# The last key batch's lower halves: all four tiles on GpSimd, in a new order

### What does this kernel compute?

```python
def softmax_kernel(data, P, is_query):
    dd = jnp.einsum('bhnd,md->bhnm', dn * data, P)
    diag = (jnp.sum(data * data, axis=-1) * 0.5 * dn * dn)[..., None]
    mx = jnp.max(dd, axis=-1, keepdims=True) if is_query else jnp.max(dd)
    return ratio * (jnp.exp(dd - diag - mx) + EPS)
...
kp = softmax_kernel(k, P, is_query=False)
k_cumsum = kp.sum(axis=-2)
ctx = jnp.einsum('bhnm,bhne->bhme', kp, v)
```

### What does the change do?

GpSimd subtracts for all four tiles of the last key batch, in the order 0, 1, 2, 3. Tile 0 stands ahead of `square_lower(0, 0)`, tiles 1 to 3 stand between `square_lower(0, 0)` and `square_lower(0, 1)`. VectorE's `key_lower` is gone, with its semaphore, and the waits count on one semaphore.

```diff
@@ SyncE, turn_hi
-                        sp.wait_ge(s_kl, 4 * B - 2)
-                        sp.wait_ge(s_kl2, 2)
+                        sp.wait_ge(s_kl, 4 * B)
@@ GpSimd, opening
             def opening():
+                key_lower(LAST, 0)
+                square_lower(0, 0)
                 key_lower(LAST, 1)
-                square_lower(0, 0)
+                key_lower(LAST, 2)
+                key_lower(LAST, 3)
                 square_lower(0, 1)
-                key_lower(LAST, 0)
                 square_lower(0, 2)
                 weight_float(0, 0)
@@ TensorE
             def last_lowers():
                 pe.wait_ge(s_kh, 4 * B)
                 pe.wait_ge(s_xl, B)
-                pe.wait_ge(s_kl, 4 * B - 2)
-                pe.wait_ge(s_kl2, 2)
+                pe.wait_ge(s_kl, 4 * B)
@@ VectorE
-            def key_lower(q):
-
-                dve.wait_ge(s_kh, 4 * LAST + q + 1)
-                dve.tensor_tensor(kx[:, LO, q, :], k_sc[:, q, :], kx[:, HI, q, :], ALU.subtract).then_inc(s_kl2, 1)
-
@@ VectorE, opening
                 projection_lo(0, 1)
                 score_max(0, 0)
-                key_lower(2)
                 score_shift(0, 0)
                 shifted_scores(0, 0)
-                key_lower(3)
                 square_hi(0, 2)
```

More of the change, by code:

```diff
@@ L271, in build @@
         s_kl = sem("key_exp_lo")
-        s_kl2 = sem("last_key_exp_lo")
         s_sum = sem("sums_mm")
```

### Where does the old version spend its time?

The page is one execution under the profiler, slowest core; times in us unless marked ns, Lnnn a source line. Parts: engine busy times, 40 slices in busy tenths (PEclk is TensorE's granted clock), DMA queues, the critical chain, the costliest instruction groups (busy, mean ns, idle before and its releaser), DMA issues.

```text
span 842.2 us, 17222 instructions
## 1 busy us (share of the span) xinstructions
PE 800.2 (95%) x6041; PEld 509.1 (60%) x6041; DVE 653.0 (78%) x1368; ACT 473.2 (56%) x808; POOL 473.7 (56%) x387
## 2 busy tenths in 40 slices
PE   6999999999999999988799999999999999998897
PEld 5445554545455465756477577586586585684665
DVE  5956647465664867898998988989989989989444
ACT  4753645637364554454764855846837828737332
POOL 2552524334253323565885885975867868867623
PEclk9989999999999999999999999999999999999999
DMA  8702012020202000230341422513402403404200
GB/s 321 210 1 51 4 48 51 1 50 0 50 0 51 0 2 6 47 86 26 63 90 32 108 58 57 115 22 75 113 18 69 112 12 81 100 12 100 57 32 26
DMA packets 95824, 49.59 MB, mean 59 GB/s; under 512 B 84546, under 2 KB 89226, under 8 KB 95778
## 3 DMA queue, kind: packets, MB, share of 16 engines
q1 hardware_dynamic: 95778, 48.99, 23.4%
HBM read 24.79 MB, written 4.25 MB: 34 GB/s over the span
## 4 chain that ended last, share of the span: by engine, by line
PE 41%; issue 17%; POOL 17%; DVE 15%; ACT 3%; POOLq 0%; DVEq 0%; ACTq 0%
PE bank L747 10%; PE bank L763 9%; POOL kexp L505 6%; POOL w L505 3%; PE bank L915 3%; PE bank L966 2%; POOL work L574 2%; PE bank L780 2%; PE bank L996 2%; PE bank L1014 2%; POOL rstd L509 2%; POOL xhat L505 2%; DVE qsum L2030 1%; DVE mx L1998 1%; DVE featT L2051 1%
## 5 line engine op out<-in xcount | busy, mean ns | idle before, releaser
L505 POOL TENSOR_TENSOR wkp_s<-sq_f,wkp_s 128x512 f16<-128x512 f32 x64 | 82.8, 1293 | 51.2 <-DVE wkp_s L1994 51.2
L505 POOL TENSOR_TENSOR kexp<-scores,kexp 128x1024 f16<-128x1024 f32 x30 | 65.4, 2182 | 57.6 <-ACT kexp L1381 57.6
L915 PE MATMUL bank<-hT,wq_s 128*128 (+1 forms) x384 | 94.5, 383 | 0.0
L747 PE MATMUL bank<-wk_s,hT 128*128 128x512 f16 x384 | 93.3, 379 | 0.6 <-DVE wkp_s L1796 0.6
L763 PE MATMUL bank<-kexp,xhat 128*128 128x512 f16 x384 | 90.7, 384 | 2.8 <-DVE kexp L1984 1.4
L747 PE MATMUL bank<-wkp_s,hT 128*128 128x512 f16 x384 | 93.3, 379 | 0.0
L1811 DVE TENSOR_REDUCE kdg<-sq_f 128x8 f32<-128x512 f32 x64 | 43.7, 683 | 60.3 <-ACT sq_f L1371 60.3
L996 PE MATMUL bank<-xhat,wi_s 128*128 128x512 f16 x336 | 81.7, 379 | 2.9 <-DVE hT L2420 1.6
L574 POOL TENSOR_TENSOR work<-work,qrec 128x512 f32<-128x512 f32 x64 | 69.8, 1091 | 25.3 <-DVE qrec L2033 25.3
L505 POOL TENSOR_TENSOR w<-work,w 128x512 f16<-128x512 f32 x64 | 74.6, 1170 | 11.0 <-ACT w L1459 11.0
L1014 PE MATMUL bank<-wo_s,kexp 128*128 128x256 f16 x672 | 77.6, 272 | 0.0
(11 more groups left out here) (197 smaller groups left out, 1766.0 us busy)
## 6 DMA issues: line engine op xcount, KB each, us to landing
x_in<-in_L_attn_x SPq DMA_DIRECT2D x16, 512.0 KB, 3.6
work<-k_scratch SPq DMA_DIRECT2D x7, 512.0 KB, 4.0
out_x<-xhat SPq DMA_DIRECT2D x7, 512.0 KB
scores<-w SPq DMA_TRANSPOSE x128, 2.5
row_a<-rows_scratch SPq DMA_DIRECT2D x8, 256.0 KB, 3.5
hT<-in_wk_t SPq DMA_DIRECT2D x1, 1024.0 KB, 6.8
featT<-in_L_attn_Wk SPq DMA_DIRECT2D x1, 1024.0 KB, 8.8
kexp<-in_L_attn_Wq SPq DMA_DIRECT2D x1, 1024.0 KB, 7.9
```

What stands on the lines that cost most here:

```text
L505: return pool.tensor_tensor(out, value, hi, ALU.subtract)
L747: op = pe.matmul(dst[:, :], hT[:, b, st, c, j * P:(j + 1) * P], w[:, mv, c, half * T:(half + 1) * T], start=(a == 0 and c == 0), stop=(a = ...
L915: op = pe.matmul(bank[PROJ_BANKS[p % 2]][:, :], wq_s[:, st, c, p * P:(p + 1) * P], hT[:, b, mv, c, :], start=(a == 0 and c == 0), stop=(a ...
```

### What were the times without the change?

| | |
|---|---|
| median of 3 runs | 843.84 us (843.49 to 844.74) |
| the profiled execution's own time | 844.07 us |
| its span in the profile | 842.2 us |
| TensorE matmul (PE) busy | 800.2 us (95%) |
| VectorE (DVE) busy | 653.0 us (78%) |
| ScalarE (ACT) busy | 473.2 us (56%) |
| GpSimd (POOL) busy | 473.7 us (56%) |
| L1984, `key_lower` on VectorE, two times | 1211 and 2357 ns |

### Faster or slower?

About level: a run takes 0.49% more time than it did.

| | before | after |
|---|---|---|
| median | 843.84 us (843.49 to 844.74) | 847.30 us (847.15 to 849.13), 5 runs |
| ratio | | 1.0049, 95% interval 1.0035 to 1.0063 |
| the profiled execution's own time | 844.07 us | 847.17 us |
| its span | 842.2 us | 845.4 us |
| VectorE / GpSimd busy | 653.0 / 473.7 us | 652.5 / 477.3 us |

The change makes the kernel 3.5 us slower by the medians, half a per cent, and the interval lies clear of 1. The lines of the file have moved: `lower` is L503, the diagonals are L935, the scores L925; the feature products are still L763.

The account below looks back on a forecast made before the run. The prediction took TensorE to be bound by the last key batch's lower halves; GpSimd's tiles and second square would start the features 2.6 to 3.0 us late, giving 843.8 + 2.9 = 846.7 us, range 845.5 to 848.2.

Parts of the forecast that it names:

- The second square falls behind tiles 1, 2 and 3, and TensorE's diagonal waits for it: On GpSimd in the last key batch: square_lower(0,1) follows three tiles and ends near 321.5 us, holding diag(0,1) on TensorE.
- Each tile takes 2.13 us and the square 1.16, so the diagonal runs near 321.6: GpSimd's list from 313.01 us: first square 1.16, three tiles at 2.13 each to 320.56, second square to about 321.5.
- The score and diagonal take 0.9 us more, so that the features are 2.6 us late, or 3.0 with some low clock: On TensorE ahead of the first feature product L763: it starts near 322.6 us in place of 320.00.
- Nothing behind absorbs the delay: After the features: TensorE works without a gap to 348 us, VectorE waits at 351.07, so the whole shift reaches the end.
- VectorE, freed of 3.57 us, could give time back: VectorE and ScalarE chain behind 351 us: earlier inputs give back 2 us or more, for 844.5; no change 0.11, faster 0.04.
- free of cost: GpSimd's tile 0 in the last key batch: done early, before the 309.44 us row, so it costs nothing.
- The total of 2.9 us: Whole kernel: the delay of the first feature product reaches the end in full, 843.8 + 2.9 = 846.7 us.

### Why the prediction came out as it did

The main cause of the loss is that GpSimd, behind the first square of query batch 0, does three tiles of the last key batch in a row (6.49 us of subtractions) and the second square only after them. TensorE stood idle for 4.68 us at the diagonal that needs this square, with everything behind it in TensorE's list held up; the first feature product started 3.44 us later than before, counted from the start of the key stage's last contexts product (L780), and the time rose from 843.84 to 847.30 us. About 2.1 us of this are the three tiles in a row, and about 1.3 us the square's place behind them: with the square alone moved back ahead of the three tiles the kernel took 845.99 us.

Without that row behind the first square the loss is gone. With tiles 2 and 3 back on VectorE and the other two in their new places the kernel took 841.89 us (ratio 0.9983, interval 0.9974 to 0.9993; at a clock of 0.990, 843.26 against 843.81 us before). With all four tiles on GpSimd, but two of them ahead of both squares and held until two short VectorE steps were done, it took 842.70 us (ratio 0.9992, interval 0.9983 to 1.0001; at a clock of 0.992, 842.19 against 842.17 us before). Without that hold the same order was 1.45 us slower than before at a clock of 0.992. So GpSimd can do all four tiles at no cost, if they stand in the right places of its list.

Point by point:

- *The second square falls behind tiles 1, 2 and 3, and TensorE's diagonal waits for it.* Right: the idle time before the diagonal is 4.68 us, released by that square. With the square alone moved back ahead of the three tiles the time fell by only 1.3 us, to 845.99, since TensorE then waits 3.93 us for tile 3 itself. The prediction followed the later of the two ends, and did not say that the tiles alone already cost 2.1 us.
- *Each tile takes 2.13 us and the square 1.16, so the diagonal runs near 321.6.* Nearly: the tiles took 2.16 us each and the square held the chain for 1.30 us. The whole new trace is 1.74 us late at L780, ahead of the change. On the scale of the kernel before, GpSimd's last tile ended at 322.36 - 1.74 = 320.62, against 320.56 forecast, and the diagonal started at 323.71 - 1.74 = 321.97, 0.4 us later than forecast.
- *The score and diagonal take 0.9 us more, so that the features are 2.6 us late, or 3.0 with some low clock.* Under-sized: after the 4.68 us without a matmul TensorE was granted half the clock, and the two steps took 1.47 us (323.71 to 325.18). The start moved by 3.44 us. The low clock was not a new cost but one that moved: the first feature product took 3.56 us in place of 4.44, so the second one is 2.56 us late.
- *Nothing behind absorbs the delay.* Right: in the runs with the same mean clock the loss is 3.4 us at 0.988 and 3.45 us at 0.990 (two runs of the changed kernel each). The two traces alone show it less cleanly. The diagonal after the contexts comes at 353.8 us in the new trace against 350.7 before, but in this are 1.74 us that the new trace was late on arrival, and 1.2 us that it made up from 344 to 348 us, where only the kernel before had half clock. A cleaner pair is the kernel before and the changed kernel with tile 1 alone moved ahead of the first square, which had the stretch at 344 us too: its first feature product started 1.91 us later than before and ran at full clock, 1.69 us shorter, and the diagonal after the contexts came 45.26 us after L780 against 45.04, so the 0.22 us that were left had passed through.
- *VectorE, freed of 3.57 us, could give time back; the prediction saw little to support it.* It did not: VectorE's busy time fell only from 653.0 to 652.5 us. The freed steps were partly spent beside GpSimd's longer row, where a VectorE scaling of 128x8 took 2.01 us in place of 0.17, a cast 0.99 in place of 0.43, and a multiplication 1.64 in place of 0.68. Together they took 3.4 us longer, about what was freed. The first of them ran beside tile 0, which the prediction had as free of cost, and it cost TensorE nothing: the step that waits for the context copy behind it came 6.25 us after the contexts began, against 6.24 before. What the other two weigh is not shown.
- *The total of 2.9 us.* It was 3.46 us. The mis-sized term is the step from the end of GpSimd's last tile to the first feature product: 2.0 us forecast (320.56 to 322.6), 2.82 us measured (322.36 to 325.18). The time still fell into the range of 845.5 to 848.2 us; which clock a run gets moves it as far as that error does, and one of the five runs, at a clock of 0.985, took 849.13 us.

On TensorE's order the Trainium skill, "TensorE: Matmul & The Clock Gate", section "The mechanism", says that matmuls start and end strictly in program order. The trace agrees: no matmul runs between the end of the projection at about 319.0 and the late diagonal at 323.71, although the last tile that the next feature product needs was done at 322.36. With the feature product moved ahead of that diagonal in the list, TensorE's gap was 3.47 us in place of 4.68.

### What carries over to other kernels?

Before work is moved to an engine with low busy time, read its list as a queue: add up what would stand between two of its steps that another engine waits for, and put the moved work into an idle stretch ahead of the first of them. Here GpSimd had 3.75 us idle ahead of the first square, and using them for one more tile, with the second square ahead of the remaining tiles and the short VectorE steps let past first, was the difference between 847.16 and 843.45 us at a clock of 0.990. An engine's share of the span, 56% for GpSimd, says nothing of such a stretch.

### What did the runs show of the hardware?

- A GpSimd subtraction of 128x1024 and a short VectorE step exclude each other in some pairings. With two GpSimd tiles back to back, VectorE's scalings of 128x8 and 128x56 took 2.02 and 2.04 us; with GpSimd held until they were done they took 0.17 and 0.19 us. The copy from a PSUM bank to SBUF was not slowed (1.73 us with GpSimd tiles beside it, 1.72 us without). The Trainium skill, "Trainium Architecture — The Big Picture", section "What this means for kernel authors", calls the port pair that VectorE and GpSimd share an exclusive lock and no split of bandwidth; the traces agree, since each short step ended about when a GpSimd tile did. That cost 1.31 us of TensorE's time in the two kernels that had two tiles ahead of the first square and no hold, through a copy queued behind the locked steps; one tile there (2.01 us for the first scaling) cost TensorE nothing.
- The mean granted clock differed between executions of one kernel, from 0.987 to 0.992 for the kernel before and from 0.985 to 0.994 for the changed kernel with tile 1 alone moved ahead of the first square. For the kernel with the feature product ahead of the diagonal the mean time fell from 844.78 us at 0.992 to 842.90 at 0.994 (four runs each): 1.9 us. One half-clock stretch more or less is about that much (the one from 344 to 348 us in the kernel before, at 0.58, lost 4 us x 0.42 = 1.7 us of clock). That is as large as what most of these edits are worth, so medians of kernels whose runs had different clocks should be read with care.
- Gaps of like length were not followed by the same clock. A gap of 1.44 us at 320 us was followed by half clock in the kernel before, and its feature product took 4.44 us. With tile 1 alone moved ahead of the first square the gap was longer, 2.18 us at 321 us, and the clock stayed full: the product took 2.75 us.
